# A gated delta layer: level products in opposite column halves, and the three engines' orders of a turn rewritten

**Profile.** The page is one execution under the profiler, slowest core; times in us unless marked ns, Lnnn a source line. Parts: engine busy times, 40 slices in busy tenths (PEclk is TensorE's granted clock), DMA queues, the critical chain, the costliest instruction groups (busy, mean ns, idle before and its releaser), DMA issues. The chain is left out here.

```text
span 1975.4 us, 29575 instructions
## 1 busy us (share of the span) xinstructions
PE 1821.7 (92%) x9996; PEld 1330.3 (67%) x9996; DVE 1281.8 (65%) x3321; ACT 1005.3 (51%) x2341; POOL 147.1 (7%) x124
## 2 busy tenths in 40 slices
PE   6899999999999999999999754899998899999897
PEld 4678768777876877787687752555555656776654
DVE  5778788788878788888888758322223634454535
ACT  5667776676677667667766431211112244444421
POOL 1011011101101110110111000000000000000000
PEclk8999999999999999999999877899999999999999
DMA  2101110110111011011101100122331000000010
GB/s 88 33 13 29 38 38 7 34 39 16 26 36 40 6 33 40 14 28 38 38 7 22 22 32 0 55 80 79 91 93 59 27 27 27 14 13 13 17 42 29
DMA packets 134866, 68.43 MB, mean 35 GB/s; under 512 B 108720, under 2 KB 117424, under 8 KB 134448
## 3 DMA queue, kind: packets, MB, share of 16 engines
q1 hardware_dynamic: 134704, 66.45, 13.1%
HBM read 59.01 MB, written 7.41 MB: 34 GB/s over the span
## 5 line engine op out<-in xcount | busy, mean ns | idle before, releaser
L436 PE MATMUL ps<-xT,w_in 128*128 128x512 f32 x512 | 227.3, 602 | 13.3 <-DMA w_in<-in_w_in 7.1
L436 PEld LDWEIGHTS ps<-xT,w_in 128*128 128x128 f32 x512 | 97.8, 193 | 133.3 <-issue 124.4
L1379 PE MATMUL ps<-xT,m_w 128*128 128x512 f32 x400 | 181.9, 598 | 0.7 <-PEq L107 0.7
L918 DVE SCALAR_TENSOR_TENSOR conv<-raw,conv_cur,conv 128x1020 f32<-128x1020 f32 (+2 forms) x96 | 121.2, 1276 | 44.0 <-ACT conv L695 41.7
L1416 ACT ACTIVATE m_sg<-ps 128x512 f32<-128x512 f32 x50 | 29.9, 597 | 221.1 <-PE ps L1379 221.1
L1459 DVE TENSOR_TENSOR m_mid<-ps,m_weight 128x512 f32<-128x512 f32 x44 | 30.5, 692 | 165.4 <-PE ps L1379 165.4
L918 DVE SCALAR_TENSOR_TENSOR vT<-raw,conv_cur,vT 128x1020 f32<-128x1020 f32 (+2 forms) x96 | 135.2, 1409 | 2.3
L1379 PEld LDWEIGHTS ps<-xT,m_w 128*128 128x128 f32 x400 | 76.6, 192 | 76.5 <-issue 74.0
L462 PE MATMUL ps<-w_z,xT 128*128 128x256 f32 x512 | 126.2, 379 | 0.0
L590 PE MATMUL ps<-w_out,E 128*128 128x256 f32 x512 | 116.9, 382 | 0.0
L462 PEld LDWEIGHTS ps<-w_z,xT 128*128 128x128 f32 x512 | 96.0, 190 | 19.5 <-issue 7.7
(11 more groups left out here) (291 smaller groups left out, 4005.8 us busy)
## 6 DMA issues: line engine op xcount, KB each, us to landing
m_w<-in_m_w SPq DMA_DIRECT2D x25, 384.0 KB, 3.4
w_in<-in_w_in SPq DMA_DIRECT2D x16, 512.0 KB, 4.6
m_weight<-m_comb_rows SPq DMA_DIRECT2D x20, 256.0 KB, 4.3
x_w<-in_x_w SPq DMA_DIRECT2D x8, 640.0 KB, 3.9
w_z<-in_w_in SPq DMA_DIRECT2D x16, 256.0 KB, 3.1
w_out<-in_w_out SPq DMA_DIRECT2D x16, 256.0 KB, 2.9
d_blocks_out<-blk_uu SPq DMA_DIRECT2D x16, 256.0 KB, 3.0
f_raw<-in_f_w SPq DMA_DIRECT2D x8, 384.0 KB, 3.0
```

The costliest lines, as they stand in the source:

```text
L436: done = pe.matmul(ps[:, 2 * (ct % 2) + h, :], w_in[:, c, ct * P:(ct + 1) * P], k.xT[:, c, h * 512:(h + 1) * 512], start=c == 0, stop=c == ...
L918: ins = dve.scalar_tensor_tensor(to, src, conv_cur[:, w:w + 1], to, ALU.mult, ALU.add)
L1379: done = pe.matmul(ps[:, 4 + 2 * half + m, :], w_gu[q][:, m, c, :], k.xT[:, c, half * HALF:(half + 1) * HALF], start=c == 0, stop=c == KT - 1)
```

**Old kernel.**

- time, median of 3: 1980.15 us (1978.9 to 1982.85)
- profiled execution: time, span: 1977.17 us, 1975.4 us
- TensorE busy: 1821.7 us, 92%
- VectorE busy: 1281.8 us, 65%
- ScalarE busy: 1005.3 us, 51%
- mean granted TensorE clock: 0.953
- output projection of the turns (L590), first and last start: 128.7 us, 1161.9 us

**Task.**

```python
attn = -(einsum('bhcid,bhcjd->bhcij', k_beta, key) * decay_mask)   # strictly lower triangular
attn = fori_loop(1, chunk, correction_step, attn) + eye(chunk)      # (I - attn)^-1
value_corrected = attn @ v_beta
k_cumdecay = attn @ (k_beta * exp(g))
def chunk_step(last, c):
    intra = where(upper, 0, (q_i @ k_i.T) * decay_mask_i)
    v_new = v_i - k_cumdecay_i @ last
    out = exp(g_i) * (q_i @ last) + intra @ v_new
    return last * exp(g_last) + (k_i * exp(g_last - g_i)).T @ v_new, out
out = rmsnorm(out * silu(x @ W_z)) * norm_w @ W_out
```

**Patch.** The units are numbered so that batches 0 and 2 fill the first half of the unit dimension and batches 1 and 3 the second. In the levels a pair of batches (0, 1 or 2, 3) takes turns matmul by matmul, one with its 64 outputs on PSUM partitions 0 to 63, the other on 64 to 127. In level 0 the second product of a pair is one matmul a unit number with both batches in one 128 x 128 block diagonal right side (`U_second`, now loaded by 8 transfers a turn instead of 4). In level 2 the matmuls contract over 64 partitions instead of 128. First products go to the bank of the pair's first batch, second products to that of its second. The projections of column blocks 2 and 3 go between the products of level 0 and between levels 0 and 1; the decay sums go to banks 0 to 3 and ahead of the solve. VectorE takes level 0's x ahead of the second block's taps, does the v taps and the scales around levels and solve instead of after it, and does the last four `Im` products after all of `Bm`; the move of the blocks starts when `Bm` is done. ScalarE's copies and exponentials follow the same order.

```diff
-        U_second = sb("U_second", [P // 2, NU, P // 2])
-        Xs = [sb("Xs0", [P // 2, NU, P])] + ...
+        U_second = sb("U_second", [P, B // 2, UC, P])
+        Xs = [sb("Xs0", [P, B // 2, UC, P])] + ...
         def unit(b, h, c):
-            return b * UC + h * 2 + c
+            return (b % 2 * (B // 2) + b // 2) * UC + h * 2 + c
+        def side(b):
+            return slice(b % 2 * (P // 2), (b % 2 + 1) * (P // 2))
...
# SyncE
             def move_blocks(t):
-                sp.wait_ge(bi_ready, t * B + B)
+                sp.wait_ge(bm_ready, t * B + B)
...
                 for r in range(1, BLK, 2):
-                    sp.dma_start(U_second[half(r), :, half(r)], blocks_out[r, :, 0].rearrange("u j i -> j u i"))\
-                        .then_inc(u_loaded, 16)
+                    for w in range(2):
+                        at = slice(w * (P // 2) + half(r).start, w * (P // 2) + half(r).stop)
+                        sp.dma_start(U_second[at, :, :, at].rearrange("p v i n -> p (v i) n"),
+                                     blocks_out[r, w * (NU // 2):(w + 1) * (NU // 2), 0].rearrange("u j i -> j u i"))\
+                            .then_inc(second_loaded, 16)
...
# TensorE
+            def sum_decays(t, q, *batches):
+                pe.wait_ge(cur_ready, t + 1)
+                for b in batches:
+                    pe.wait_ge(raw_done, t * 4 + 3 + b // 2)
+                    if b == 0:
+                        pe.wait_ge(sse_ready, t + 1)
+                    ...                       # the five matmuls of products, now to ps[:, b, :]
+                    done.then_inc(decay_sum, 1)
...
             def products(t, q, peeled=False):
-                ...                           # decay sums of four batches
-                project_z(t, B, peeled=peeled)
                 for b in range(B):
-                    pe.wait_ge(decay_ready, at + b)
+                    if not peeled:
+                        pe.wait_ge(ox_ready, at - B + b)
                     pe.matmul(bank(b), kq[q][:, 2 * b, 0, :], ...).then_inc(kk0_ready, 1)
+                project_z(t, B, peeled=peeled)
...
-            def level(t, n):                  # all x products, batch by batch, then all y products
+            def times_first(t, n):
+                for pair in range(B // 2):
+                    pe.wait_ge(x_added if n == 0 else ut_done, ... both batches of the pair)
                     for i in range(UC):
-                            done = pe.matmul(half_tile(b, i)[top], B_second[n][:, u, :], UTs[n][:, u, :], ...)
+                        for b in (2 * pair, 2 * pair + 1):
+                            if n < LV - 1:
+                                done = pe.matmul(half_tile(2 * pair, i)[side(b)], B_second[n][:, u, :], UTs[n][:, u, :], ...)
+                            else:
+                                done = pe.matmul(half_tile(2 * pair, i)[side(b + 1)], Bm[top, u, low], UTs[n][top, u, :], ...)
+                    done.then_inc(x_ready, 1)
+            def times_second(t, n):
+                for pair in range(B // 2):
+                    pe.wait_ge(xs_ready, at + (pair + 1 if n == 0 else 2 * pair + 2))
+                    for i in range(UC):
+                        if n == 0:
+                            done = pe.matmul(bank(2 * pair + 1)...[:, :, i, :], Xs[n][:, pair, i, :], U_second[:, pair, i, :], ...)
+                            continue
+                        for b in (2 * pair, 2 * pair + 1):   # to half_tile(2 * pair + 1, i)[side(b)]
...
             def turn(t, q, more):
                 if more:
                     pe.wait_ge(w_loaded, t * 16 + 32)
-                    for ct in range(4):
+                    for ct in range(2):
                         project(t + 1, ct)
-                level(t, 0)
-                level(t, 1)
+                    project(t + 1, 2, (0,))
+                times_first(t, 0)
+                if more: project(t + 1, 2, (1,))
+                times_second(t, 0)
+                if more: project(t + 1, 3)
+                times_first(t, 1)
+                times_second(t, 1)
                 if more:
                     norms(t + 1)
-                level(t, 2)
+                    sum_decays(t + 1, 1 - q, 1)
+                times_first(t, 2)
+                if more: sum_decays(t + 1, 1 - q, 2)
+                times_second(t, 2)
+                if more: sum_decays(t + 1, 1 - q, 3, 0)
                 solve(t, q, more)
...
# ScalarE, turn
-                    for ct in range(3): tap(n, ct)
-                    silu(n, o, 0); square(n, o, 1); silu(n, o, 1); square(n, o, 0)
-                    tap(n, 3)
-                    warm; extend_u(t); solve(t, q); decays(n, o); root_k(n)
+                    for ct in range(2): raw_copy(n, ct); tap(n, ct)
+                    silu(n, o, 0); square(n, o, 1); raw_copy(n, 2); tap(n, 2); silu(n, o, 1); square(n, o, 0)
+                extend_ut(t); raw_copy(n, 3); extend_u(t); warm; decays(n, o)
+                solve(t, q); take_cross(n); tap(n, 3); root_k(n)
                 squares(t, 0, *range(EARLY, B)); squares(t, 1, *range(B)); root_out(t)
+                silu(n, o, 2)
                 copy_out(t)
-                silu(n, o, 2)
                 gate_z(n, o); silu(n, o, 3); scale_v(n, o); pack(n)
...
# VectorE, turn
                     take_conv(n); take_gates(n, o); taps(n, 0)
-                    taps(n, 1)
-                for m in range(LV): level(t, m)
+                take_x(t, 0)
+                taps(n, 1)
+                take_y(t, 0); take_x(t, 1); take_y(t, 1)
+                scales(n, o)
+                take_x(t, 2); take_y(t, 2)
+                tap(n, 2, 1)
                 solve(t, q, more)             # tap(n, 2, 2) and tap(n, 2, 3) inside, where scales was
-                    taps(n, 2)
                     coefficients(n, o)        # Im of the second chunk now after all of Bm
```

More of the change, by code:

```diff
@@ L428, in turn_rows, with project @@
                 done.then_inc(rows_turned, 1)
-            def project(t, ct):
-                if ct >= 2:
+            def project(t, ct, chunks=range(KT)):
+                if ct >= 2 and 0 in chunks:
                     pe.wait_ge(raw_done, t * 4 + ct - 1)
-                for c in range(KT):
+                for c in chunks:
                     for h in range(2):
@@ L476, in turn_v @@
                     done.then_inc(vt_ready, 1)
+            def sum_decays(t, q, *batches):
[4 more added lines that the diff above has]
+                        pe.wait_ge(sse_ready, t + 1)
+                    pe.matmul(ps[:, b, :], id_bf, neg_bf.unsqueeze(1).to_broadcast([P, UC, P]), start=True, stop=False)
+                    for h in range(GQA):
+                        pe.matmul(ps[:, b, h * S:(h + 1) * S], pick_cur[q][:, 0, h:h + 1].to_broadcast([PARTS * HV, P]),
+                                  rows[:, b * S:(b + 1) * S], start=False, stop=False)
+                    for c in range(2):
+                        done = pe.matmul(ps[:, b, :].rearrange("p (h c n) -> p h c n", h=GQA, c=2)[:, :, c, :],
+                                         rows[:, (2 * b + c) * P:(2 * b + c + 1) * P],
+                                         pick_cur[q][:, 1, :].unsqueeze(2).to_broadcast([PARTS * HV, GQA, P]), start=False, stop=c == 1)
+                    done.then_inc(decay_sum, 1)
             def products(t, q, peeled=False):
-                pe.wait_ge(c_ready, t + 1)
                 at = t * B + 1
@@ L516, in level @@
                     pe.wait_ge(packed, t * (LV - 1) + n + 1)
-                for b in range(B):
+                for pair in range(B // 2):
                     if n == 0:
-                        pe.wait_ge(x_added, t * B + b + 1)
+                        pe.wait_ge(x_added, t * B + 2 * pair + 2)
                     else:
-                        pe.wait_ge(ut_done, at_ut + b)
+                        pe.wait_ge(ut_done, at_ut + 2 * pair + 2)
+                    if n == LV - 1:
+                        pe.sem_inc(x_seen, 1)
@@ L522, in level @@
                     for i in range(UC):
[L523 to L527, removed]
+                        for b in (2 * pair, 2 * pair + 1):
+                            u = unit(b, 0, 0) + i
+                            if n < LV - 1:
+                                done = pe.matmul(half_tile(2 * pair, i)[side(b)], B_second[n][:, u, :], UTs[n][:, u, :],
+                                                 start=True, stop=True)
+                            else:
+                                done = pe.matmul(half_tile(2 * pair, i)[side(b + 1)], Bm[top, u, low], UTs[n][top, u, :],
+                                                 start=True, stop=True)
@@ L528, in level @@
                     done.then_inc(x_ready, 1)
+            def times_second(t, n):
+                at = t * XS_OF_TURN + XS_BEFORE[n]
+                low = slice(P // 2, P)
                 if n == 0:
-                    pe.wait_ge(u_loaded, t * (24 * BLK) + 24 * BLK)
```

(134 more changed lines are left out.)

86 lines of the change are left out of this document (34 added, 52 removed).

**After the run.** Slower: a run takes 1.8% more time than it did.

The kernel took 2018.05 us (median of 4 runs, 2014.71 to 2018.31), against 1979.53 us for the kernel before: a ratio of 1.0185, 95% interval 1.0164 to 1.0207. The change made it 38 us slower, outside the range that was forecast and on the other side. The profiled execution took 2018.31 us, its span 2016.5 us.

What follows compares the result with a forecast made beforehand. TensorE was taken to bound a delta-layer turn, except where the block inverse's levels make it wait. About 5 us a turn times 15 turns gave 75 us, taken as 70: 1910 us, range 1875 to 1950.

Steps and rivals of the forecast that it cites:

- The levels hold 5 us of waits, from products of about 2 us each: Delta layer, projections to solve: some 5 of 18.2 us are TensorE waits; a product's 32 level matmuls issue in about 2.
- The clock: Delta layer, between projections and solve: a granted clock of 0.76 in part was noted, with no saving or cost given.
- Level 1 starts at 18 instead of 20.4 us, limited by the loads of U: Start of a delta turn: level 1 begins at 18 us, not 20.4; U's last load issued at 12.5, four more transfers ahead.
- Levels 1 and 2 take 10 instead of 11.8 us: Delta layer, level 1 to the solve: 10 us instead of 11.8, with the decay sums between the products.
- The products behind the solve start 3.5 us sooner, and 1.5 to 2 of it stay: After the solve: products start 3.5 us sooner; turning the output still waits for coefficients and squares, so 1.5 to 2 stay.
- The way to slower: waits for two batches and later loads delay level 1 by 2 us: Level 1 starts 2 us later, TensorE has nothing to fill; 30 us lost over 15 turns, about 2010 us; chance slower 0.09.

**Why the prediction was wrong.**

The prediction expected 1910 us (1875 to 1950), by 5 us saved in each of 15 turns, with work moved into TensorE's waits. The change cost 38 us: 2018.05 against 1979.53 us.

**Main cause: TensorE's clock.** A turn of the delta layer spends 16.5 us at half clock where it spent 3.4 us. In the changed kernel the granted clock falls to 0.50 (1.2 of 2.4 GHz) 2.5 to 6 us after level 1 starts and comes back only in the solve, 14 to 17 us later, in every turn. What that costs was measured in the changed kernel with seven spare matmuls a turn put between its levels' products (1973.55 us in all, 45 us less in spite of the added work). In one and the same execution of it nine turns had no half clock and five had 13 to 14 us: the same instructions from level 1 to the first key product took 23.9 us at full clock and 30.2 us with the fall. Its ten executions differ by 0.40 us for each us at half clock. The changed kernel has 403 - 186 = 217 us more at half clock than the kernel before; at 0.40 that makes 87 us. The stretches say the same: level 1 to the key product takes 29.6 us in the changed kernel, 5.7 us above those 23.9, in 15 turns 86 us. Without these 87 us it would have taken about 1931 us, an estimate.

**What brought it on: the overlap in opposite column halves.** With only the order of the level matmuls changed, so that the two batches of a pair run one after the other, the kernel took 1979.72 us, 38 us less, though every such product takes longer to issue (0.97 instead of 0.69 us for 16 matmuls at full clock). Half clock fell from 16.5 to 8.1 us a turn. That is somewhat under two thirds of the way back to the 3.4 us of the kernel before; the rest stays with the other parts of the change, and which of them was not isolated. What is seen beside it: with the overlap the products are done sooner and TensorE waits longer, 1.33 instead of 1.05 us between the pairs of level 1's first product. From level 1 to the solve it stands idle for 2.2 us with the overlap, 1.6 to 1.7 us without it, and not at all in the kernel before. That the clock goes down on this lower load is an inference, not shown; against a simple form of it stands that without the overlap the clock mostly fell some us later, about the decay sums, with TensorE busy without a pause since the norms began. The overlap worked as such: level 0's first product of 32 matmuls takes 1.15 us instead of 2.08 us. The Trainium skill (TensorE: Matmul & The Clock Gate, Part 1: The HAM clock gate) says that the array's half rate is the default and that activity releases it; the trace agrees in direction: with the slower products, and so less idle time between them, there was less time at half clock (8.1 against 16.5 us a turn). The same page's section "A second HAM failure mode: psum-queue depth-cycling" tells of short idle times between groups of matmuls that make the clock swing; the trace has such a picture: the longest wait of TensorE in a turn of the changed kernel is 1.33 us, and the clock goes down all the same.

The other steps:

- *The levels hold 5 us of waits, from products of about 2 us each.* Wrong. The 18.2 us from projections to solve were read in a turn with 6.8 us at half clock. In a turn at full clock the stretch takes 16.3 us, with no recorded wait of TensorE in it; level 0's second product alone takes 3.7 us (64 x 128 weights, 0.12 us a matmul), level 1's two take 2.5 us each, some 0.5 us more than work alone. Eight spare matmuls put into the old levels took 0.62 us each from start to start, 5.0 us, and made a turn 4.6 us longer. There was nearly nothing to fill.
- *The clock.* A granted clock of 0.76 around levels 0 and 1 of the kernel before was seen and given no price, and no way was named in which the change could move it: its term was put at nothing and measured some 87 us.
- *Level 1 starts at 18 instead of 20.4 us, limited by the loads of U.* The size was right (17.4 us in the mean), the limit was not: in the turn that starts at 572.1 TensorE was done with the projections at 589.1 and waited 0.35 us for blocks that VectorE turned, and the four more transfers did no harm. Putting the two late projections back ahead of level 0 delayed level 1 to 21.6 us, with TensorE idle for 4 to 5 us ahead of it, and the kernel to 2072.49 us.
- *Levels 1 and 2 take 10 instead of 11.8 us.* Wrong even at full clock: 13.1 us (without the overlap) against 10.6 in the kernel before. The count took the four decay sums, 2.6 us, off the far side of the solve and did not put them in ahead of it, where no wait holds them. With the sums alone put back behind the solve the kernel took 2014.52 us, 3.5 us less: 4.7 us won in one stretch, 4.6 lost in the next.
- *The products behind the solve start 3.5 us sooner, and 1.5 to 2 of it stay.* The start was right, 10.6 us behind the solve instead of 14.2 at full clock. More stayed than forecast, some 3 us: the rest of the turn grew by only 0.6 us.
- *The way to slower: waits for two batches and later loads delay level 1 by 2 us.* Not it: level 1 came 2.5 us sooner in the mean. Half clock was not among the rivals at all.

At full clock, then, the new order without the overlap has turns of 65.9 us (four turns) where the old had 68.7 (three turns): 2.8 us a turn, not 5. Times 15 turns that is about 42 us, a little over half of what was forecast. Against it stand the 87 us of the clock: 45 us slower by this sum, 38 measured.

Open is why the clock falls in some turns and not in others with the same instructions, and why spare matmuls on top of the separated batches did worse (1999.75 us) than separation alone. The overlap with TensorE's old order all back was not tried, so whether it would bring the clock down there is not shown.

**What to carry to other kernels.**

A change that makes short matmuls quicker without shortening the waits between them lowers the share of time in which TensorE works, and can, as here, lose more by its clock than the matmuls gave. Before counting on it, read the granted clock of the stretch, price each us at half clock (0.4 to 0.5 us here), and see whether what sets the pace is another engine. Before work is moved "into waits", take the start-to-start time of the matmuls there, in a turn at full clock: a product with small outputs may be all work. And work moved ahead of a point on the path must be added there in the sum as well as taken off behind it.

**What the runs showed of the hardware.**

- Half clock, where a turn had any, came to some 3 to 24 us of it over all these kernels. In the changed kernel it lasted through the levels' matmuls, the norms and the decay sums, until 1.5 to 3 us into the solve, where TensorE runs 128-wide matmuls without a pause.
- In one and the same execution, turns of the same instructions took 65.0 to 68.6 us at full clock and 71.1 to 74.0 us with 13 to 14 us at half clock. Ten executions of that kernel (the one with spare matmuls in its waits) spread over 25 us (1959.79 to 1984.84), four of the changed kernel, every turn of whose profiled execution had the fall, over 4 us.
- Two streams of 64-output matmuls in opposite column halves of the array ran almost fully side by side: 32 matmuls of 128 x 64 weights by 64 columns in 1.15 us against 2.08 us in one half.
- A product with 64 x 128 weights and 64 moving columns took 0.12 us a matmul from start to start, twice as much as one with 128 x 64 weights and 64 columns (0.06 us). Matmuls with 128 x 128 weights and 128 columns, four times as large, took 0.11 us each (sixteen in 1.8 us).
- In turns with the fall but without the overlap the clock went down with TensorE busy without a pause for 2 us or more, and it stayed down for 10 to 14 us through an almost unbroken run of decay sums and level products.
